# A four-layer graph network on eight cores: DRAM layouts, bias, first tiles, copies and order of the engines

## The chip, the cores and the metric

The kernel runs on the 8 cores of one Trainium2 chip. Each core takes two of sixteen graphs and runs the same program; nothing is sent between cores. The metric is the device time in microseconds of the slowest core. Engines are TensorE (PE), VectorE (DVE), ScalarE (ACT), GpSimd (POOL) and SyncE (SP), which issues all DMAs.

## The reference, cut to what matters

For each graph x is 512x256 and adj is 512x512, of 0 and 1, symmetric and with ones on the diagonal. Four layers follow each other.

```
# layer 0: 8 heads of 32, pre-norm transformer block with an edge bias
nx = ln(x, ln1);  q, k, v = nx @ wq + bq, nx @ wk + bk, nx @ wv + bv
bias = where(adj > 0, 0.1 * adj * adj, -inf)
x1 = x + softmax(q @ k.T / sqrt(32) + bias) @ v @ wo + bo
x  = x1 + gelu(ln(x1, ln2) @ w1 + b1) @ w2 + b2
# layer 1: 8 heads, masked attention;  x = ln(x + attention(x, adj == 0 masked) @ Wo + bo)
# layer 2: the same with one head of 256
# layer 3: mean of x over the neighbours of each of four labels, then gates
out = relu(agg @ Wd.T + bd)
r = sigmoid(out @ Wri.T + bri + x @ Wrh.T + brh);  z = sigmoid(... Wzi, Wzh)
n = tanh(out @ Wni.T + bni + r * (x @ Wnh.T + bnh))
x = ln((1 - z) * n + z * x)
```

## The kernel before

A matrix product is made of float32 parts: `product` (L301, L302, L303) multiplies a high part by a high part, a high by a low and a low by a high, and a step that writes an activation therefore comes in pairs, `hi` (a copy with rounding) and `lo` (the difference).

The program has two phases with a barrier between them (L274). The encoder phase has four passes: `@0` and `@1` are layer 0 of the core's graphs 0 and 1, `@2` and `@3` are layer 1 of the same graphs. It also makes layer 2 of graph 0. The graph phase makes layer 2 of graph 1 and layer 3 of both.

A pass has 32 attention tiles of 128 rows by 512 columns, one for each of 8 heads and 4 row blocks. For each tile TensorE makes `score` (L711), VectorE `row` (L1071: add the bias, scale, take the minimum), ScalarE `exp` (L887), TensorE `turn` (four transposes, L718), VectorE or ScalarE `copy` (L1079 or L893), and for each four tiles TensorE makes a `mix` (L731). There are 3 banks for scores (`SCORES`), 4 buffers of probabilities (`PROBS`) and 2 banks for turns. Scores need the `stack` of a head: q and k parts, gathered by four DMAs for each head (L600), 16 for each half of the heads (`stack0` and `stack1`). `place` says which head and row block a tile is:

```python
def place(i):
    return i // (NT * GH), i // GH % NT, i % GH
```

Other steps: `qk`, `v` and `project` are the products around the attention; `up` and `down` are the MLP, with `hi` on GpSimd (L685) and `lo` on VectorE (L1137); `res` (L633) and `addb2` (L637) add bias vectors to the residual on GpSimd; `mlpw`, `nextsplit`, `thirdsplit` and `latesplit` split weights there. `firstw.4` and `firstw.5` load w1 and w2, 1 MB each; `nextw` loads weights of layer 1 into the place of layer 0's, once q and k (`qk.3@1`) or v of graph 1 are done. `warm` are matmuls on an identity whose results nobody reads (L704).

The bias of layer 0 is made from adj by four steps for each graph: `mask` (L1150, VectorE), `noedge` (L1154, VectorE, the mask of the later layers), `square` (ScalarE), and four `edge` (L1159, VectorE).

In the graph phase `count` and `mean` (L1654) make the averages over the labels, `gatebias` (L1624) adds two pairs of bias vectors of 128x2, and at the end come the products of the gates (`gate`), `reset` (L1665), `candin`, `change` and `new` (L1670, L1675, L1679) on VectorE, `keep` (L1373) on GpSimd, the transposes `turnn` (L1508), and the layer norm `stats3`, `centre` and `norm3` (L1698).

The order of all steps is written out by hand, one string for each engine and phase, in `ORDERS`; an engine works through its string (`steps_of`), and waits at each step for what it needs. An entry `kind.i@g` is a step, its number and its pass or graph.

Of the kernel before, what the change touches and what calls it, by code (L numbers as in the profile page):

```python
# [71 lines left out]

def steps_of(orders, engine):

    for step in orders[engine].split():
# [8 lines left out]
            warm.0@0 turna.0@0 turna.1@0 warm.1@0 qk.0@0 qk.1@0 warm.2@0 v.0@0 v.1@0 qk.2@0 qk.3@0 turna.0@1 warm.3@0  # L84
            score.0@0 score.1@0 turna.1@1 warm.4@0 score.2@0 turn.0@0 turn.1@0 v.0@1 score.3@0 score.4@0 score.5@0
            turn.2@0 v.1@1 turn.3@0 score.6@0 score.7@0 turn.4@0 score.8@0 turn.5@0 score.9@0 mix.0@0 score.10@0
            turn.6@0 turn.7@0 qk.0@1 turn.8@0 score.11@0 score.12@0 turn.9@0 mix.1@0 score.13@0 turn.10@0 score.14@0
            score.15@0 turn.11@0 score.16@0 turn.12@0 qk.1@1 turn.13@0 score.17@0 score.18@0 turn.14@0 turn.15@0
# [5 lines left out]
            score.9@1 turn.4@1 project.0@0 project.1@0 mix.0@1 score.10@1 turn.5@1 turn.6@1 score.11@1 score.12@1
            turn.7@1 turn.8@1 score.13@1 turnb.0@0 turnb.1@0 turn.9@1 turn.10@1 mix.1@1 score.14@1 score.15@1
            turn.11@1 score.16@1 turn.12@1 up.0@0 turn.13@1 score.17@1 up.1@0 turn.14@1 score.18@1 up.2@0 up.3@0
            up.4@0 up.5@0 turn.15@1 mix.2@1 mix.3@1 score.19@1 score.20@1 turn.16@1 down.0@0 turn.17@1 down.1@0 up.6@0
            score.21@1 turn.18@1 turn.19@1 up.7@0 score.22@1 score.23@1 mix.4@1 score.24@1 turn.20@1 score.25@1
# [1649 lines left out]
```

## Time and profile before

| | us |
|---|---|
| median of 3 runs (lowest to highest) | 414.59 (414.18 to 414.65) |
| the profiled execution | 413.71 |
| its span, core 0 | 411.9 |
| spans of cores 0 to 7 | 411.9, 405.3, 409.6, 405.6, 406.3, 410.7, 411.1, 405.3 |

The rows further on are of this profiled execution. The span of a core goes from its first to its last instruction. Rows give start and duration in us, the engine, the line, the operation with its output and inputs, and in brackets how long the engine had been idle and what ended the wait. The time of the kernel is that of the slowest core, which is core 0 here.

### The profile page before, as it was taken

Reading aid. Unit: us, or ns where it says so; the run is one execution under the profiler, and the core shown is the slowest. Engines: PE = TensorE matmul, PEld = TensorE weight load, DVE = VectorE, ACT = ScalarE, POOL = GpSimd, SP = SyncE. Lnnn points to the kernel's source line nnn. Section 1 sums busy time; section 2 is a strip of 40 time slices with the busy share of each in tenths; the row PEclk is TensorE's granted clock in tenths of the full one; section 3 lists DMA queues with packets and bytes.
Section 4 is the critical chain, followed back from the end, with each engine's and each line's share of the span. In section 5 each row is a group of like instructions: output and inputs, shape, how many; then the busy total and the mean of one; then the engine's idle time right before and its main releaser. Section 6 shows DMA issues by size and latency. Waiting matters only on the chain. (4 is left out here: it accounts for less than half of the span.)

```text
span 411.9 us, 9038 instructions; the slowest of 8 cores (405.3 to 411.9 us)
## 1 busy us (share of the span) xinstructions
PE 383.2 (93%) x3274; PEld 331.6 (80%) x3274; DVE 302.4 (73%) x688; ACT 250.5 (61%) x512; POOL 90.8 (22%) x93
## 2 busy tenths in 40 slices
PE   7999997999999999999999999996989999999961
PEld 6888886778998878789889888984978988888851
DVE  3899987896477697775779978877476885355595
ACT  2489997878977678976888878752323241312120
POOL 1100191056710012552600110011085100021031
PEclk9999999999999999999999999999899999999995
DMA  6897957800000685020365500000780000000011
GB/s 177 242 203 184 230 132 155 221 1 2 2 2 2 154 206 128 2 77 28 77 143 128 119 2 0 3 2 2 186 275 0 2 0 2 2 0 2 0 52 51
DMA packets 21899, 32.85 MB, mean 80 GB/s; under 512 B 2784, under 2 KB 10464, under 8 KB 21856
## 3 DMA queue, kind: packets, MB, share of 16 engines
q1 hardware_dynamic: 21856, 32.28, 31.2%
q8 instruction: 27, 0.44, 0.4%
q14 instruction: 16, 0.13, 0.1%
HBM read 14.44 MB, written 1.05 MB: 38 GB/s over the span
## 5 line engine op out<-in xcount | busy, mean ns | idle before, releaser
L887 ACT ACTIVATE encoder_prob<-encoder_prob,encoder_low 128x512 f32<-128x512 f32 x128 | 91.4, 718 | 5.3 <-DVE encoder_low L1071 4.7
L718 PE MATMUL encoder_turn_bank<-shared_ident,encoder_prob 128*128 128x128 f32 x512 | 74.3, 276 | 1.2 <-ACT encoder_prob L887 0.6
L718 PEld LDWEIGHTS encoder_turn_bank<-shared_ident,encoder_prob 128*128 128x128 f32 x512 | 60.4, 141 | 12.6 <-issue 3.6
L893 ACT ACTIVATE encoder_probT<-encoder_turn_bank 128x512 f32<-128x512 f32 x80 | 47.0, 592 | 21.5 <-PE encoder_turn_bank L718 20.4
L711 PE MATMUL encoder_score_bank<-encoder_stack 128*128 128x512 f32 x128 | 52.6, 450 | 3.0 <-DMA encoder_stack<-shared_parts 2.2
L1071 DVE CUSTOM_DVE_ANT_0 encoder_prob<-encoder_score_bank,shared_bias_arrived 128x512 f32<-128x512 f32 x64 | 42.3, 684 | 9.2 <-PE encoder_turn_bank L718 4.8
L1071 DVE CUSTOM_DVE_ANT_0 encoder_prob<-encoder_score_bank,shared_no_edge 128x512 f32<-128x512 f32 x64 | 42.6, 683 | 6.7 <-PE encoder_turn_bank L718 3.6
L1079 DVE COPY encoder_probT<-encoder_turn_bank 128x512 f32<-128x512 f32 x48 | 32.9, 685 | 4.8 <-PE encoder_turn_bank L718 4.7
L731 PE MATMUL encoder_mix_bank<-encoder_probT,encoder_value 128*32 128x128 f32 x1024 | 33.8, 275 | 0.0
L731 PEld LDWEIGHTS encoder_mix_bank<-encoder_probT,encoder_value 128*32 128x32 f32 x1024 | 26.3, 109 | 5.6 <-issue 5.2
L711 PEld LDWEIGHTS encoder_score_bank<-encoder_stack 128*128 128x128 f32 x128 | 22.6, 190 | 8.1 <-DMA encoder_stack<-shared_parts 2.7
L887 ACT ACTIVATION_READ_ACCUMULATOR encoder_prob<-encoder_prob,encoder_low 128x1 f32 x128 | 24.6, 192 | 0.0
L608 POOL TENSOR_SCALAR encoder_veps<-encoder_mean_var 128x4 f32<-128x4 f32 x6 | 1.5, 253 | 97.6 <-DVE encoder_mean_var L1045 97.6
L1137 DVE TENSOR_TENSOR encoder_hidden<-shared_gelu,encoder_hidden 128x512 fp32r<-128x512 f32 x16 | 16.1, 1029 | 5.9 <-POOL encoder_hidden L685 5.9
L301 PE MATMUL encoder_dense<-shared_w2h,encoder_hidden 128*128 128x256 f32 x64 | 18.5, 289 | 1.0 <-issue 1.0
L303 PE MATMUL encoder_dense<-shared_w2l,encoder_hidden 128*128 128x256 f32 x64 | 18.0, 282 | 0.0
L302 PE MATMUL encoder_dense<-shared_w2h,encoder_hidden 128*128 128x256 f32 x64 | 18.0, 281 | 0.0
L1373 POOL TENSOR_TENSOR shared_xres<-shared_xres,graph_prob 128x512 f32<-128x512 f32 x4 | 6.5, 1634 | 49.2 <-ACT graph_prob L1559 49.2
L1471 PE MATMUL graph_bank<-shared_feats,graph_probT 128*128 128x258 f32 x64 | 15.5, 286 | 2.0 <-DVE shared_bias_arrived L1654 2.0
L685 POOL CAST encoder_hidden<-shared_gelu 128x512 fp32r<-128x512 f32 x16 | 10.2, 651 | 30.9 <-ACT shared_gelu L958 20.9
L1550 ACT ACTIVATE graph_mapped_hi<-graph_bank 128x512 fp32r<-128x512 f32 x8 | 4.7, 599 | 20.2 <-PE graph_bank L303 20.2
L704 PE MATMUL encoder_mix_bank<-shared_ident 128*128 128x128 f32 x112 | 15.5, 299 | 1.6 <-POOL shared_ident L619 1.6
(373 smaller groups left out, 1058.0 us busy)
## 6 DMA issues: line engine op xcount, KB each, us to landing
encoder_stack<-shared_parts SPq DMA_DIRECT2D x64, 128.0 KB, 2.4
encoder_stack<-shared_adj SPq DMA_DIRECT2D x48, 128.0 KB, 3.2
encoder_stack<-encoder_hidden SPq DMA_DIRECT2D x16, 128.0 KB, 3.3
shared_xres<-x SPq DMA_DIRECT2D x4, 256.0 KB, 4.1
shared_gelu<-adj SPq DMA_DIRECT2D x1, 1024.0 KB, 11.3
...
```

The lines of the kernel that those rows point to most:

```text
L301: pe.matmul(out, lh, rh, start=first, stop=False)
L302: pe.matmul(out, ll, rh, start=False, stop=False)
L303: return pe.matmul(out, lh, rl, start=False, stop=last)
L704: pe.matmul(mix_bank[:, 0, 0:P], ident[:], ident[:], start=True, stop=True)
L711: pe.matmul(score_bank[:, n % SCORES], stack[b][:, 0, h, q * P:(q + 1) * P], stack[b][:, 1, h], start=True, stop=True).then_inc(scores, 1)
L718: mm = pe.transpose(turn_bank[:, n % 2, b * P:(b + 1) * P], prob[:, n % PROBS, b * P:(b + 1) * P], ident[:])
L731: mm = pe.matmul(mix_bank[HD * h:HD * (h + 1), 0, q * P:(q + 1) * P], value[s][:, t, HD * (GH * b + h):HD * (GH * b + h + 1)], probT[:, qu ...
L887: act.activation(prob[:, n % PROBS], prob[:, n % PROBS], ACT.Exp, bias=low[s][:, column(i):column(i) + 1], scale=-1.0, accum_out=total[s][ ...
L893: act.activation(probT[:, n // GH % 2, n % GH], turn_bank[:, n % 2], ACT.Copy)\
L1071: dve.tensor_tensor_reduce(prob[:, n % PROBS], score_bank[:, n % SCORES], (bias if g < GRAPHS else no_edge)[s][:, q], -HEAD_SCALE, 3e38, A ...
L1079: dve.tensor_copy(probT[:, n // GH % 2, n % GH], turn_bank[:, n % 2]).then_inc(copied_dve, 1)
L1137: dve.tensor_tensor(hidden[:, 1, i % 4], gelu[:, i % 4], hidden[:, 0, i % 4].bitcast(F32), ALU.subtract).then_inc(hid_lo.of(g), 1)
```

## The change

It has five parts. First, the layouts: x, adj, its transpose and all weights are cut into tiles on the host, so that what a partition gets of a tensor lies in one piece in DRAM, and out is written the same way. Second, the bias: `mask` is gone; `steep` on ScalarE makes 2^90 (adj − 1/2), and `edge` takes the minimum of that and of 0.1 adj² instead of the sum; `noedge` goes to GpSimd and is made from the square. Third, the first eight tiles of pass 0 take two row blocks of each head in turn, where they took four heads of a row block. Fourth, a copy is free between VectorE and ScalarE: each of the two turn banks has its own semaphore, and the order says who copies. `raw` may be done by VectorE, too. Fifth, a new order for all engines.

```diff
-def copied_by_dve(n):
-    return n % TILES * 2 // 5 != (n % TILES + 1) * 2 // 5
...
-def rows(ap):
-    return ap.rearrange("(t p) n -> p t n", p=P)
+def tiled(a):
+    return np.ascontiguousarray(a.reshape(-1, P, a.shape[-1]).transpose(1, 0, 2))
...
-        copied_dve, copied_act = ph.sem("copied_dve"), ph.sem("copied_act")
+        copied = [ph.sem(f"copied{n}") for n in range(2)]
...
-        def place(i):
+        def place(i, g):
+            if g == 0 and i < 2 * GH:
+                return 0, i % 2, i // 2
             return i // (NT * GH), i // GH % NT, i % GH
...
         def wait_copied(eng, n):
+            eng.wait_ge(copied[n % 2], n // 2 + 1)
...
-                        sp.dma_start(shared.adj_of[g], rows(a["adj"][g])).then_inc(adj_loaded.of(g), 16)
+                        sp.dma_start(shared.adj_of[g], a["adj"][g]).then_inc(adj_loaded.of(g), 16)
...
+                    elif k == "noedge":
+                        adj_squared.wait(pool, g, 1)
+                        pool.tensor_scalar(no_edge[g][:], shared.adj_of[g].bitcast(F32), 0.0, MASKED, ALU.is_equal, ALU.mult)\
+                            .then_inc(no_edge_made.of(g), 1)
...
+                    elif k == "steep":
+                        adj_loaded.wait(act, g, 16)
+                        act.activation(bias[g][:], shared.adj_of[g], ACT.Copy, scale=STEEP, bias=-STEEP / 2)\
+                            .then_inc(bias_made.of(g), 1)
                     elif k == "square":
-                        bias_made.wait(act, g, 1)
-                        no_edge_made.wait(act, g, 1)
...
+                    elif k == "raw":
+                        dve.wait_ge(mixed, TILES // GH * g + NT * (i + 1))
+                        mix_lo.wait(dve, g - 1, i + 1)
+                        dve.tensor_copy(raw[:, i], mix_bank[:, 0]).then_inc(mix_raw, 1)
...
-                    elif k == "mask":
-                        adj_loaded.wait(dve, g, 16)
-                        dve.tensor_scalar(bias[s][:], shared.adj_of[g], 0.0, MASKED, ALU.is_le, ALU.mult)\
-                            .then_inc(bias_made.of(g), 1)
...
-                                                 scalar=0.1 / HEAD_SCALE, in1=bias[s][:, i], op0=ALU.mult, op1=ALU.add)\
+                                                 scalar=0.1 / HEAD_SCALE, in1=bias[s][:, i], op0=ALU.mult, op1=ALU.min)\
...
         "pool": """
-            rstd2.0@1 hi.0@1 hi.1@1 hi.2@1 hi.3@1 res.0@2 addb2.0@1 hi.4@1 hi.5@1 nextsplit.3@2 hi.6@1 hi.7@1
...
+            hi.6@0 hi.7@0 rstd2.0@1 res.0@2 addb2.0@1 hi.0@1 hi.1@1 hi.2@1 hi.3@1 hi.4@1 hi.5@1 hi.6@1 hi.7@1
```

The last lines stand for the tables; in them `warm.0` and `warm.1` also move ahead of the first transposes `turna.0@0`, and on GpSimd `noedge.0@0`, `mlpw.0`, `noedge.0@1` and `res.0@1` follow `res.0@0`. Three places show how the order moves instructions.

The first is SyncE's queue between the second half of the stacks of pass 0 (`encoder_stack1<-encoder_hidden`) and those of pass 1. Before:

```order
L600 DMA encoder_stack1<-encoder_hidden 32x2x512 x8
L565 DMA shared_w1l_arrived<-L0_gnn_w1 128x2x1024
L565 DMA shared_w2l_arrived<-L0_gnn_w2 128x8x256
L600 DMA encoder_stack0<-shared_parts 32x2x512 x16
L600 DMA encoder_stack1<-shared_adj 32x2x512 x4
L575 DMA encoder_wvl_arrived<-L1_gnn_Wv 128x2x256
L600 DMA encoder_stack1<-shared_adj 32x2x512 x4
L575 DMA encoder_wql_arrived<-L1_gnn_Wq 128x2x256
```

After (`shared_w1l_arrived<-L0_gnn_w1` stands further up now, ahead of `encoder_stack1<-encoder_hidden`):

```order
L604 DMA encoder_stack1<-encoder_hidden 32x2x512 x8
L566 DMA encoder_rows0<-rows0 128x512
L584 DMA shared_adj_arrived<-rows1 128x1024
L604 DMA encoder_stack0<-shared_parts 32x2x512 x8
L579 DMA encoder_wql_arrived<-L1_gnn_Wq 128x512
L604 DMA encoder_stack0<-shared_parts 32x2x512 x8
L579 DMA encoder_wkl_arrived<-L1_gnn_Wk 128x512
L569 DMA shared_w2l_arrived<-L0_gnn_w2 128x2048
L604 DMA encoder_stack1<-shared_adj 32x2x512 x16
```

Of the stacks of pass 1 (`encoder_stack0<-shared_parts`) the load of Wq of layer 1, `nextw.0@2`, now stands between heads 0, 1 and heads 2, 3, and the load of w2 stands behind all four instead of ahead of them.

The second is VectorE at the start of the graph phase. `shared_columns` of 128x2 is `gatebias`, L1654 (L1663 after) is `mean`, `late_wdl` is `wdlo`. Before:

```order
L1633 TENSOR_SCALAR graph_probT0<-shared_adj_arrived 128x2048 x2
L1583 TENSOR_TENSOR graph_value1<-graph_bank1,graph_value1 128x512
L1579 TENSOR_TENSOR shared_w1l<-graph_bank1,shared_w1h 128x512
L1572 TENSOR_TENSOR late_wdl<-late_wdl_arrived,late_wdh 128x1024
L1594 ISA graph_prob1,graph_low1<-graph_bank1,shared_no_edge1 128x512
L1594 ISA graph_low1 128x1
L1644 TENSOR_SCALAR graph_count0<-graph_bank0 128x4
L1646 RECIPROCAL graph_count0<-graph_count0 128x4
L1654 SCALAR_TENSOR_TENSOR shared_bias0_arrived<-graph_bank0,graph_count0,late_rows2 128x256
L1624 TENSOR_TENSOR shared_columns<-shared_columns 128x2 x2
L1583 TENSOR_TENSOR graph_value1<-graph_bank1,graph_value1 128x512
L1654 SCALAR_TENSOR_TENSOR shared_bias0_arrived<-graph_bank0,graph_count0,late_rows2 128x256 x3
```

After:

```order
L1584 TENSOR_TENSOR shared_w2l<-graph_bank1,shared_w2l 128x512
L1633 TENSOR_TENSOR shared_columns<-shared_columns 128x2 x2
L1584 TENSOR_TENSOR shared_w2l<-graph_bank1,shared_w2l 128x512
L1588 TENSOR_TENSOR shared_w1l<-graph_bank1,shared_w1h 128x512
L1642 TENSOR_SCALAR graph_probT0<-shared_adj_arrived 128x2048 x2
L1592 TENSOR_TENSOR graph_value1<-graph_bank1,graph_value1 128x512
L1588 TENSOR_TENSOR shared_w1l<-graph_bank1,shared_w1h 128x512
L1592 TENSOR_TENSOR graph_value1<-graph_bank1,graph_value1 128x512
L1653 TENSOR_SCALAR graph_count0<-graph_bank0 128x4
L1655 RECIPROCAL graph_count0<-graph_count0 128x4
L1663 SCALAR_TENSOR_TENSOR shared_bias0_arrived<-graph_bank0,graph_count0,late_rows2 128x256 x2
```

`gatebias` moved from behind the first `mean` to the second place of the phase; `wdlo` moved behind the second row.

The third is VectorE at the end, where graph 0 has the names with 0 and graph 1 those with 1. Before:

```order
L1692 SCALAR_TENSOR_TENSOR shared_bias0_arrived<-graph_bank0,graph_mean_var0,late_rows2 128x256 x2
L1684 BN_STATS graph_stat0<-graph_bank0 128x6 x2
L1687 BN_AGGR graph_mean_var0<-graph_stat0 128x2 x2
L1692 SCALAR_TENSOR_TENSOR shared_bias0_arrived<-graph_bank0,graph_mean_var0,late_rows2 128x256 x2
L1698 SCALAR_TENSOR_TENSOR shared_bias0_arrived<-shared_bias0_arrived,graph_rstd0,late_rows2 128x256 x4
L1665 SCALAR_TENSOR_TENSOR graph_prob1<-graph_bank1,shared_columns,graph_prob1 128x512
L1675 SCALAR_TENSOR_TENSOR graph_prob1<-graph_prob1,shared_bias0_arrived 128x512
L1670 SCALAR_TENSOR_TENSOR shared_bias0_arrived<-graph_bank1,shared_columns,graph_prob1 128x512
L1679 TENSOR_TENSOR graph_prob1<-shared_xres1,graph_prob1 128x512
L1675 SCALAR_TENSOR_TENSOR graph_prob1<-graph_prob1,shared_bias0_arrived 128x512
```

After:

```order
L1693 BN_STATS graph_stat0<-graph_bank0 128x6 x2
L1696 BN_AGGR graph_mean_var0<-graph_stat0 128x2 x2
L1701 SCALAR_TENSOR_TENSOR shared_bias0_arrived<-graph_bank0,graph_mean_var0,late_rows2 128x256 x4
L1707 SCALAR_TENSOR_TENSOR shared_bias0_arrived<-shared_bias0_arrived,graph_rstd0,late_rows2 128x256 x2
L1684 SCALAR_TENSOR_TENSOR graph_prob1<-graph_prob1,shared_bias0_arrived 128x512
L1674 SCALAR_TENSOR_TENSOR graph_prob1<-graph_bank1,shared_columns,graph_prob1 128x512
L1688 TENSOR_TENSOR graph_prob1<-shared_xres1,graph_prob1 128x512
L1679 SCALAR_TENSOR_TENSOR shared_bias0_arrived<-graph_bank1,shared_columns,graph_prob1 128x512
L1684 SCALAR_TENSOR_TENSOR graph_prob1<-graph_prob1,shared_bias0_arrived 128x512
L1688 TENSOR_TENSOR graph_prob1<-shared_xres1,graph_prob1 128x512
L1707 SCALAR_TENSOR_TENSOR shared_bias0_arrived<-shared_bias0_arrived,graph_rstd0,late_rows2 128x256 x2
```

Of the four operations of `norm3` of graph 0 (L1698, L1707 after) two now stand behind all of graph 1's candidate.

## Rows read from the trace of the kernel before

**Rows 1.** Page, part 1: busy us, share of the span, instructions.
```profile
PE 383.2 (93%) x3274; PEld 331.6 (80%) x3274; DVE 302.4 (73%) x688; ACT 250.5 (61%) x512; POOL 90.8 (22%) x93
```

**Rows 2.** View of the cores: span and mean clock.
```profile
core 0: 411.9 us, clock 0.979
core 1: 405.3 us, clock 0.987
...
core 6: 411.1 us, clock 0.979
```

**Rows 3.** Waits of TensorE, core 0: us in total, times, longest.
```profile
PE graph_bank L1508 <- DVE graph_prob L1679: 4.0, 1, 4.0
...
PE encoder_score_bank L711 <- DMA encoder_stack<-shared_parts: 2.2, 2, 2.1
PE graph_bank L1471 <- DVE shared_bias_arrived L1654: 2.0, 1, 2.0
...
PE encoder_dense L301 <- issue: 1.0, 1, 1.0
```

**Rows 4.** Windows, core 0: busy us of each engine, clock, DMA share, GB/s.
```profile
26.00:60.00 34.00, 33.69 (x341) 28.18 (x343) 32.31 (x80) 33.07 (x79) 9.70 (x6) 1.00 0.80 188
60.00:72.00 12.00, 9.93 (x131) 8.15 (x122) 8.15 (x22) 9.30 (x21) 2.86 (x2) 0.93 0.69 148
...
100.00:286.00 186.00, 181.68 (x1787) 157.68 (x1785) 144.44 (x334) 144.05 (x298) 41.25 (x43) 1.00 0.25 59
```

**Rows 5.** The same windows, core 1.
```profile
60.00:72.00 12.00, 12.00 (x163) 9.91 (x160) 10.09 (x26) 11.76 (x27) 1.21 (x1) 1.00 0.68 161
```

**Rows 6.** Timeline of TensorE, core 0, 64 to 72 us: start, us, [idle before].
```profile
69.53 0.50 PE L711 MATMUL encoder_score_bank<-encoder_stack 128*128 128x512 f32 x1 [2.07 <-DMA encoder_stack<-shared_parts]
```

**Rows 7.** Timeline of SyncE's issues, core 0, 52 to 72 us.
```profile
54.00 11.76 SPq L600 DMA_DIRECT2D encoder_stack<-shared_parts  x16
```

**Rows 8.** Windows at 70 and 72 us, core 0.
```profile
70.00:72.00 2.00, 2.00 (x14) 2.00 (x13) 1.28 (x3) 1.29 (x3) 0.00 (x0) 0.59 0.88 166
72.00:74.00 2.00, 2.00 (x10) 1.75 (x8) 0.81 (x3) 2.00 (x6) 0.00 (x0) 0.55 0.90 245
```

**Rows 9.** L1624: VectorE and GpSimd timelines of core 0, its line on core 1.
```profile
303.06 2.31 DVE L1624 TENSOR_TENSOR shared_columns<-shared_columns 128x2 f32<-128x2 f32 x2
...
302.41 2.39 POOL L1350 TENSOR_TENSOR shared_xres<-shared_xres,late_rows 128x1024 f32<-128x1024 f32 x1
...
L1624 DVE TENSOR_TENSOR shared_columns<-shared_columns x2: 147/276/405, 298.2 to 298.5; 128x2 f32<-128x2 f32 x2
```

**Rows 10.** Timelines of VectorE and GpSimd, core 0, at 165 us.
```profile
165.45 2.61 DVE L1137 TENSOR_TENSOR encoder_hidden<-shared_gelu,encoder_hidden 128x512 fp32r<-128x512 f32 x1
...
165.12 2.39 POOL L633 TENSOR_TENSOR shared_xres<-shared_xres,shared_adj_arrived 128x1024 f32<-128x1024 f32 x1
```

**Rows 11.** Timelines of VectorE and TensorE, core 0, the end.
```profile
394.30 3.74 DVE L1698 SCALAR_TENSOR_TENSOR shared_bias_arrived<-shared_bias_arrived,graph_rstd,late_rows 128x256 f32<-128x256 f32 x4 [0.50 <-POOL graph_rstd L1358]
397.95 0.74 DVE L1665 SCALAR_TENSOR_TENSOR graph_prob<-graph_bank,shared_columns,graph_prob 128x512 f32<-128x512 f32 x1
...
402.12 1.97 PE L1508 MATMUL graph_bank<-shared_ident,graph_prob 128*128 128x128 f32 x8 [3.97 <-DVE graph_prob L1679]
```

**Rows 12.** The page's line on DMA packets.
```profile
DMA packets 21899, 32.85 MB, mean 80 GB/s; under 512 B 2784, under 2 KB 10464, under 8 KB 21856
```

**Rows 13.** Timeline of VectorE, core 0, the first 27 us.
```profile
20.93 1.23 DVE L1154 TENSOR_SCALAR shared_no_edge<-shared_adj_arrived 128x2048 bf16<-128x2048 int32 x1 [0.99 <-DMA shared_adj_arrived<-adj]
...
26.63 0.68 DVE L1071 CUSTOM_DVE_ANT_0 encoder_prob<-encoder_score_bank,shared_bias_arrived 128x512 f32<-128x512 f32 x1
```

**Rows 14.** Timeline of TensorE, core 0, the first 14 us.
```profile
1.55 6.16 PE L704 MATMUL encoder_mix_bank<-shared_ident 128*128 128x128 f32 x36 [1.55 <-POOL shared_ident L619]
...
10.18 3.29 PE L704 MATMUL encoder_mix_bank<-shared_ident 128*128 128x128 f32 x28
```

**Rows 15.** Timeline of ScalarE, core 0: the square of graph 0.
```profile
23.33 1.92 ACT L963 ACTIVATE shared_adj_arrived<-shared_adj_arrived 128x2048 f32<-128x2048 int32 x1
```

More of the change, by code:

```diff
@@ L83 @@
         "pe": """
[L84 to L88, printed above, removed]
@@ L94 @@
[L94 to L98, printed above, removed]
@@ L219 @@
+            fhi.1@1 maphi.0@1 maphi.1@1 maphi.2@1 maphi.3@1 agghi.0@0 agghi.1@0 sigmoid.0@0 maphi.4@1 maphi.5@1
+            maphi.6@1 maphi.7@1 sigmoid.1@0 sigmoid.2@0 tanh.0@0 agghi.0@1 sigmoid.3@0 agghi.1@1 tanh.1@0 sigmoid.0@1
+            tanh.0@1 sigmoid.1@1 sigmoid.2@1 sigmoid.3@1 tanh.1@1
         """,
         "dve": """
-            featslo.0@1 featslo.1@1 qlo.0@1 mask.0@0 mask.1@0 vlo.0@1 qlo.1@1 wdlo.0@0 row.0@1 count.0@0 mean.0@0
-            gatebias.0@0 vlo.1@1 mean.1@0 mean.2@0 mean.3@0 row.1@1 copylo.0@1 row.2@1 count.1@0 copylo.1@1 row.3@1
@@ L228 @@
-            count.2@1 mean.8@1 mean.9@1 reset.0@0 candin.0@0 mean.10@1 mean.11@1 count.3@1 mean.12@1 mean.13@1
-            mean.14@1 mean.15@1 agglo.0@1 agglo.1@1 reset.1@0 change.0@0 candin.1@0 change.1@0 new.0@0 new.1@0
-            reset.0@1 candin.0@1 stats3.0@0 centre.0@0 stats3.1@0 centre.1@0 norm3.0@0 norm3.1@0 reset.1@1 change.0@1
-            candin.1@1 new.0@1 change.1@1 new.1@1 stats3.0@1 stats3.1@1 centre.0@1 centre.1@1 norm3.0@1 norm3.1@1
+            featslo.0@1 gatebias.0@0 featslo.1@1 qlo.0@1 mask.0@0 mask.1@0 vlo.0@1 qlo.1@1 vlo.1@1 count.0@0 mean.0@0
@@ new lines @@
+            mean.1@0 row.0@1 mean.2@0 row.1@1 wdlo.0@0 copylo.0@1 mean.3@0 count.1@0 mean.4@0 mask.2@0 row.2@1
+            mean.5@0 row.3@1 mean.6@0 copylo.1@1 inv.0@1 x1.0@1 mask.3@0 mean.7@0 copylo.2@1 x1.1@1 maplo.4@0
+            maplo.5@0 copylo.3@1 x1.2@1 maplo.6@0 maplo.7@0 x1.3@1 stats.0@1 norm.0@1 count.2@0 mean.8@0 mean.9@0
+            mean.10@0 mean.11@0 flo.0@1 flo.1@1 count.3@0 mask.0@1 mean.12@0 mean.13@0 mask.1@1 maplo.0@1 maplo.1@1
+            mean.14@0 maplo.2@1 mean.15@0 maplo.3@1 agglo.0@0 agglo.1@0 count.0@1 mean.0@1 mean.1@1 mask.2@1 mean.2@1
@@ new lines @@
+            mean.3@1 count.1@1 mask.3@1 mean.4@1 mean.5@1 mean.6@1 maplo.4@1 mean.7@1 maplo.5@1 maplo.6@1 maplo.7@1
+            reset.0@0 count.2@1 candin.0@0 mean.8@1 mean.9@1 mean.10@1 change.0@0 mean.11@1 count.3@1 mean.12@1
+            mean.13@1 mean.14@1 mean.15@1 agglo.0@1 agglo.1@1 reset.1@0 candin.1@0 change.1@0 new.0@0 new.1@0
+            reset.0@1 stats3.0@0 candin.0@1 stats3.1@0 centre.0@0 centre.1@0 norm3.0@0 change.0@1 reset.1@1 new.0@1
+            candin.1@1 change.1@1 new.1@1 norm3.1@0 stats3.0@1 stats3.1@1 centre.0@1 centre.1@1 norm3.0@1 norm3.1@1
```

318 lines of the change are left out of this document (160 added, 158 removed).

## The prediction

> **What bounds the kernel now.** I read the page first. TensorE is busy for 93% of the span [rows 1]. TensorE is the bound, so the first question of every edit is whether it removes a wait of TensorE. The view of the cores comes second. The cores run the same program, but core 1 ends at 405.3 us and cores 0 and 6 at 411.9 and 411.1; the eight fall in two groups of four, one near each [rows 2]. The time is that of the slowest, so some 6 us of it are waits that only some of the cores meet. The waits of TensorE on core 0 name them [rows 3]. The windows place them: between 26 and 60 us TensorE is busy for 33.69 of 34.00 us, and VectorE and ScalarE for 32.3 and 33.1; between 60 and 72 us core 0 has only 9.93 of 12 us, where core 1 has 12.00 [rows 4, 5]. The rest of the loss stands at 303 us and at the end.
>
> Wait one. Score 3 of pass 1 waits 2.07 us for a head's stack [rows 6]. SyncE issued that pass's 16 stack transfers from 54.00 us in 11.76 us [rows 7], some 0.74 us each, so the last was issued at 65.76, and score 3 starts at 69.53. The clock then stands at 0.59 and 0.55 in the two windows from 70 to 74 us [rows 8], that is near the lower of the two levels, after the idle stretch.
>
> Wait two. At 303.06 two VectorE additions of 128x2 take 2.31 us together, beside a GpSimd addition of 128x1024 (2.39 us from 302.41), where the same two take 0.147 and 0.405 us on core 1 [rows 9]. The averages behind them come late, and TensorE waits 2.0 us for L1654 [rows 3]. The Trainium skill, page "SBUF — State Buffer", section "SBUF: two separate sides", says that a VectorE operation with two SBUF inputs and a GpSimd operation take a shared port pair as a lock, the loser blocked until the winner's instruction ends; the trace agrees, 2.31 us against 0.55.
>
> Wait three. In the MLP of graph 1 a `lo` step (L1137, two SBUF inputs) takes 2.61 us beside the GpSimd addition of L633 [rows 10], and a second one follows beside that of L637, and TensorE then has the 1.0 us before `down.0@1` [rows 3].
>
> Wait four. At the end TensorE waits 3.97 us for the last candidate. VectorE had started the layer norm of graph 0 at 394.30, stayed in it 3.74 us, and only then, at 397.95, began the second reset product of graph 1 [rows 11].
>
> **The change, part by part.** The profiled execution took 413.71 us for a span of 411.9; it lies 0.9 us under the median of 414.59. Terms are in span; I subtract their sum from the median.
>
> Layouts. The pieces become 2 and 8 KB instead of 1, 2 and 4 KB. What waits for a load in the head is VectorE for the last adjacency, 0.99 us at 20.93 [rows 13], and before it for x. The stacks, which make the later waits, keep their 32x2x512 shape. If the longer pieces bring nothing, 0; if they bring a fifth of the 20.9 us of loading, that is 4 us for the last load, some 1.5 for the first third of them, on which q and k rest. But both `warm.0` and `warm.1` now stand ahead of `turna.0@0`: the 36 records from 1.55 us lasted 6.16 and the 28 from 10.18 lasted 3.29 [rows 14], so TensorE comes to the first transposes at about 1.55 + 6.16 + 3.29 = 11.0 and is through them later than the 10.18 of before. Against that, two weight splits of VectorE that stood between these transposes and q, about 0.7 each as any 128x512 operation (0.68 at 26.63 [rows 13]), now stand ahead of them. 1.8 later and 1.4 back leave q where it is within 0.5. I take the first row near 26 to 27, where it is now. Term 0, bounds −1.5 and +0.7. The Trainium skill, page "DMA: Bandwidth & Descriptors", section "Specifications", asks for transfers of at least 512 B for the line rate; all pieces of x, adj and the weights were above that before, so by it the layouts give nothing, which is my term too; the page of the profile counts 2784 of 21,899 packets under 512 B [rows 12].
>
> Bias. VectorE loses two `mask` and two `noedge` of 128x2048, four operations like the one of 1.23 at 20.93 [rows 13], 4.9 us, all ahead of the first row. ScalarE gains two `steep` of the size of `square`, 1.92 us [rows 15], 3.8 us: one in a gap of ScalarE before 23 us, one in the window where ScalarE already is busy for 33.07 of 34.00 us [rows 4]. GpSimd gains two conversions of 128x2048, which no row has. From below one costs what VectorE takes, 1.23; from above twice the addition of 128x1024, 4.8 us [rows 9]. I take 2.4, since it has one input; GpSimd is busy for 9.70 of 34 us there [rows 4] and hides it. Row 0 stood behind `edge.0` and a `qlo` on VectorE; afterwards it stands behind the norm of graph 1, the same `qlo` and two edges. Net 0, bounds −1 and +1.9 (one steep in full on the path).
>
> Head by head. Six of the first eight scores need fewer heads. TensorE's wait for stacks in all of the program is 2.2 us in two pieces [rows 3], of which 2.07 is wait one. So only 0.1 us is to be gained in the first tiles. Term 0.
>
> Free copies and raws. Four raws move from ScalarE to VectorE. TensorE is the bound in the middle: between 100 and 286 us it is busy for 181.68 of 186 us [rows 4]. A better mix can give only a part of the remaining 4.3 us, of which 1.0 is wait three. Term 0, bounds −1 and +1.5, since the order of 396 steps is also new.
>
> GpSimd in the MLP. `res.0@2` and `addb2.0@1` now stand before `hi.0@1` instead of behind `hi.3@1`, so the block of rows 10 meets no `lo`. −1.0, bounds −1.2 and 0.
>
> Gate bias. `gatebias.0@0` moves from behind `mean.0@0` to the second place of the phase, before any GpSimd addition. Core 0 waited 2.0 [rows 3]. But `wdlo` (128x1024, two SBUF inputs) now stands behind row 1 and may meet the same GpSimd addition; I take back 0.5. Term −1.5, bounds −2.0 and 0.
>
> The end. `norm3.1@0` (two of the four operations of the 3.74 us [rows 11]) moves behind all of graph 1's candidate. Half of the block, 1.9 us, then lies ahead of the second reset product. But this product and the candidate also need the last gate, whose matmul ends at 402.12 − 3.97 = 398.15, when the reset product had just begun (397.95). So only what the rest of the candidate on VectorE comes sooner is gained, about half. The two operations themselves come later, beside the transposes of 1.97 us [rows 11], which hide them. −1.0, bounds −1.9 and +0.4.
>
> The stacks of pass 1. SyncE's row now holds `nextw.0@2` between the heads 0,1 and the heads 2,3: one more issue (0.74 us as the others [rows 7]) and 256 KB ahead of the critical head, and it waits until `qk.3@1` is done, with the issues of heads 2 and 3 queued behind it. That block of q and k stands two tiles earlier in TensorE's order than before, so I take the hold as nothing. In return w2's megabyte left its place before the first stack, and score 3 of pass 1 comes one block of turns later, by 0.9 us. So the head lands about 0.7 later and is needed 0.9 later. The wait stays on some cores; I count −1.0 for it and the clock behind it, between −3.8 (2.07 of wait and 1.7 of clock, since 2 us at 0.59 and 2 at 0.55 give 1.7 us of work less [rows 8]) and +1.5.
>
> New small waits in a new order: +1.0, bounds 0 and +2.
>
> Sum: 0 + 0 + 0 + 0 − 1.0 − 1.5 − 1.0 − 1.0 + 1.0 = −3.5; 414.6 − 3.5 = 411.1 us.
>
> **The rivals.** A, more is gained: the wait of pass 1 goes on all cores, and the clock stays at 1.00. For it speaks that half of the cores live without it today and end like core 1 at 405.3 [rows 2]; with the 1.8 between span and executed time and the 0.9 to the median 408.0, and with the gain at the end on these cores too 407. 405 to 409.
>
> B, little is gained: one core of eight still meets wait one and one of the new waits eats the gate bias; only the tail and the MLP remain, −2.0 + 1.5 = −0.5, 413.5 to 415.
>
> C, the queue holds: `qk.3@1` ends late after all, and `nextw.0@2` keeps SyncE from issuing heads 2 and 3 on every core. Each us of hold beyond the 0.9 of later need goes to all cores. At 3 us of hold 414.6 − 2.5 (the other terms) + 2.1 = 414.2; it would take 4.2 us of hold to come out slower.
>
> D, slower: GpSimd's new work holds VectorE. Between 45 and 58 us GpSimd now runs two conversions, a weight split and two residual additions of about 2.4 us, beside `edge` and `wlo` operations, which read two SBUF inputs like the `lo` of rows 10. That a `lo` of 128x512 took 2.61 there, where 0.68 is usual for the size [rows 13], prices a meeting at 1.9. All three engines are busy for 32.3 to 33.7 of 34 us in that window [rows 4], so VectorE can't make it up. Three meetings of the five operations that stand near: 411.1 + 5.7 = 416.8; from 2.3 meetings on the kernel is slower. Against it: the same operations met GpSimd's weight splits between 26 and 60 us before too (9.70 us busy), and TensorE lost only 0.3 us there. The Trainium skill's lock rule, same page and section, is what would do this: by it each meeting costs up to the whole GpSimd instruction.
>
> **How the numbers follow.** Forecast 0.45, A 0.22, B 0.10, C 0.10, D 0.13. 0.2% of this kernel is 0.8 us, about what a measurement can tell from no change, so the border of faster is 413.8 and that of slower 415.4. Faster: forecast and A but for 0.02, and 0.07 of B, C and D, 0.72. Same: 0.02 and 0.08 of B and C, 0.10. Slower: 0.18, that is nearly all of D and a hold above 4.2. The range of eight in ten leaves out the ends of A below 406.5 and of D above 416: 406.5 to 416. The likeliest case's own range is 409 to 413.
>
> **What would show it.** `gatebias` at 0.6 us or less, in the first 8 us of its phase, and no wait for L1654 of 2 us. `lo` of pass 1 without a 2.6. The last candidate's wait near 3.0 instead of 3.97. First row still at 26 to 27 us, TensorE busy for over 33.5 of 34 us from 26 to 60. At 66 to 71 us a stack wait of 1 to 2 us on some cores. Wrong would be: a first row at 24 us or before (layouts and bias then matter), a wait for stacks on all cores, or cores that lie closer together than 3 us.

## The result: 3.5% slower

The changed kernel takes 429.01 us (425.23 to 429.74, 4 runs), the kernel before beside it 414.38; the ratio is 1.035, 95% interval 1.031 to 1.039. The forecast was 411.1, faster. Each experiment ran beside the kernel before on the same chip, and the chip on which that took 422.47 us granted less clock in the graph phase to every kernel (0.82 from 286 to 400 us on core 0, 0.99 in the rows of before), so the times of `norm_meets_split`, `layouts_alone`, `graph_order_alone` and `clear_and_w1_late` are compared only with that 422.47. The page of the changed kernel, slowest core:

```profile
span 427.4 us, 9037 instructions; the slowest of 8 cores (418.9 to 427.4 us)
...
PE 389.5 (91%) x3274; PEld 335.6 (79%) x3274; DVE 304.7 (71%) x689; ACT 251.8 (59%) x509; POOL 105.3 (25%) x95
...
PEclk9999899696999999999999999999799999999996
...
DMA packets 15755, 32.85 MB, mean 77 GB/s; under 512 B 2784, under 2 KB 2784, under 8 KB 14944
```

The busy time of TensorE rose by 6.3 us over [rows 1] with the same 3274 instructions, and the granted clock falls in more slices. All eight cores are slower than the slowest of [rows 2]. Two of them, core 3 being the slowest:

```profile
core 0: 419.9 us, clock 0.970
...
core 3: 427.4 us, clock 0.963
```

TensorE's waits on core 3 (us in total, times, longest), beside [rows 3]:

```profile
PE encoder_dense L700 <- DVE encoder_norm L1064: 6.2, 2, 5.1
PE encoder_score_bank L720 <- DMA encoder_stack<-shared_parts: 4.9, 3, 2.5
PE graph_bank L1394 <- PEq L270: 4.2, 1, 4.2
PE graph_bank L1517 <- DVE graph_prob L1688: 3.0, 1, 3.0
PE encoder_score_bank L720 <- DMA encoder_stack<-encoder_hidden: 2.7, 2, 2.1
PE encoder_dense L700 <- DVE shared_gelu L1231: 1.8, 1, 1.8
...
PE encoder_turn_bank L727 <- ACT encoder_probT L903: 1.3, 2, 1.1
```

The wait at the end fell from 4.0 to 3.0, and the 2.0 us for L1654 are gone. But TensorE now waits 6.2 us for the norm (one piece of 5.1; the kernel before waited 2.0 for it on core 0), 4.9 and 2.7 us for stacks of pass 1 and pass 0, and 1.8 us for the norm before the last encoder transposes (0.3 before). The wait at the start of the graph phase (L1394) rose from 3.0 to 4.2; it is 3.0 in `graph_order_alone` and 4.2 or more in every version with the new encoder phase, so the new order of the graph phase does not make it, and what does stays open. The windows of core 0, which answer to [rows 4], show where TensorE loses time:

```profile
26.00:60.00 34.00, 31.27 (x306) 25.48 (x304) 31.05 (x75) 29.00 (x68) 11.29 (x4) 1.00 0.62 143
60.00:72.00 12.00, 10.79 (x129) 8.54 (x133) 9.13 (x25) 10.53 (x28) 11.09 (x3) 0.86 0.91 224
72.00:100.00 28.00, 22.60 (x235) 18.37 (x224) 25.87 (x54) 19.18 (x44) 9.86 (x8) 0.88 0.50 124
```

GpSimd's timeline on core 0 holds both causes. L679 is `noedge`, L637 `res`, L660 and L662 the splits of the MLP's weights:

```profile
48.48 2.39 POOL L637 TENSOR_TENSOR shared_xres<-shared_xres,encoder_rows 128x1024 f32<-128x1024 f32 x1 [26.51 <-DMA encoder_rows<-rows]
50.95 7.10 POOL L679 TENSOR_SCALAR shared_no_edge<-shared_adj_arrived 128x2048 bf16<-128x2048 f32 x1
58.12 1.04 POOL L660 CAST shared_w1h<-shared_w1l_arrived 128x1024 fp32r<-128x1024 f32 x1
59.24 2.35 POOL L662 TENSOR_TENSOR shared_w1l<-shared_w1l_arrived,shared_w1h 128x1024 fp32r<-128x1024 f32 x1
61.68 7.10 POOL L679 TENSOR_SCALAR shared_no_edge<-shared_gelu 128x2048 bf16<-128x2048 f32 x1
...
84.98 1.04 POOL L615 TENSOR_TENSOR encoder_rstd<-encoder_veps,shared_power 128x4 f32<-128x4 f32 x1
85.98 1.04 POOL L660 CAST shared_w1h<-shared_w1l_arrived 128x1024 fp32r<-128x1024 f32 x1
87.10 2.36 POOL L662 TENSOR_TENSOR shared_w1l<-shared_w1l_arrived,shared_w1h 128x1024 fp32r<-128x1024 f32 x1
89.39 1.11 POOL L660 CAST shared_w2h<-shared_w2l_arrived 128x1024 fp32r<-128x1024 f32 x1
90.58 2.34 POOL L662 TENSOR_TENSOR shared_w2l<-shared_w2l_arrived,shared_w2h 128x1024 fp32r<-128x1024 f32 x1
```

**Cause one: `noedge` takes 7.10 us on GpSimd**, twice, where my estimate was 2.4 and my upper bound 4.8. Its place matters as well as its length. It stands behind `res.0@0`, which waits for `rows.0`, a load that SyncE now issues at the end of its stacks: GpSimd was idle for 26.51 us before `res.0@0`, though the square that `noedge` reads was finished at 23.1 us on core 0. From 50.95 on, 2.4 us would have ended before SyncE's 54.00 of [rows 7], and 7.10 did not. A version with `noedge.0@0` ahead of `res.0@0` on GpSimd was not run, so how much of the hold the place alone would remove is not shown. Two queues stand behind the first `noedge`, since both write over the adjacency that it reads: ScalarE's `qhi.2@1`,

```profile
ACT shared_adj L991 <- POOL shared_no_edge L679: 3.9, 1, 3.9
```

with TensorE's `turn.22@0` behind it on core 0,

```profile
60.89 1.08 PE L727 MATMUL encoder_turn_bank<-shared_ident,encoder_prob 128*128 128x128 f32 x4 [2.80 <-ACT encoder_probT L903]
```

and SyncE's `loadrows`, with all stacks of pass 1 queued behind it. SyncE's timeline on core 3 (L584 is `loadrows`):

```profile
44.65 0.57 SPq L566 DMA_DIRECT2D encoder_rows<-rows  x1
60.65 0.33 SPq L584 DMA_DIRECT2D shared_adj_arrived<-rows  x1
61.09 5.90 SPq L604 DMA_DIRECT2D encoder_stack<-shared_parts  x8
```

The load of the rows was issued at 44.65, and SyncE then stood until 60.65, when `noedge` had ended on that core; the stacks of pass 1 left 7.2 us later than on the same core of the kernel before (53.93), and score 1 and 2 of pass 1 waited for them. On core 0 they left 4.6 us later (58.57 instead of the 54.00 of [rows 7]), and TensorE waited only 0.3 us for them there.

**Cause two: the norm is held by GpSimd.** VectorE's norm of four times 128x256 takes 6.68 us on core 0, from 86.39, beside the casts and subtractions of 85.98 to 92.92 above; TensorE waits for it:

```profile
86.39 6.68 DVE L1064 TENSOR_SCALAR encoder_norm<-shared_xres,encoder_mean_var,encoder_rstd 128x256 f32<-128x256 f32 x4
```

```profile
93.12 1.97 PE L700 MATMUL encoder_dense<-shared_ident,encoder_norm 128*128 128x128 f32 x8 [5.07 <-DVE encoder_norm L1064]
```

`norm2.0@1` (3.08 us beside `res.0@2`) and `norm3.0@2` (3.41 beside `res.0@3`) are held in the same way. The Trainium skill, page "SBUF — State Buffer", section "SBUF: two separate sides", names two kinds of VectorE operation that take the shared pair: those with two SBUF inputs and those in a two-port mode. I had used only the first. The trace agrees that an operation outside the first kind can be held: the norm has one tensor input and waits for the GpSimd instruction beside it. In which mode it ran, no trace shows.

### The profile page after: what moved, and what is told of

Read it like the earlier page. It is cut to its first block and busy times, and to the rows that moved or that the text cites. A ratio compares the mean times of both kernels' runs of the same rounds, so it can differ in the third digit from the quotient of the medians.

```text
span 427.4 us, 9037 instructions; the slowest of 8 cores (418.9 to 427.4 us)
## 1 busy us (share of the span) xinstructions
PE 389.5 (91%) x3274; PEld 335.6 (79%) x3274; DVE 304.7 (71%) x689; ACT 251.8 (59%) x509; POOL 105.3 (25%) x95
## 2 busy tenths in 40 slices
DMA packets 15755, 32.85 MB, mean 77 GB/s; under 512 B 2784, under 2 KB 2784, under 8 KB 14944
## 5 line engine op out<-in xcount | busy, mean ns | idle before, releaser
L727 PE MATMUL encoder_turn_bank<-shared_ident,encoder_prob 128*128 128x128 f32 x512 | 75.6, 280 | 1.5 <-ACT encoder_probT L903 1.3
L903 ACT ACTIVATE encoder_probT<-encoder_turn_bank 128x512 f32<-128x512 f32 x79 | 46.0, 592 | 23.8 <-PE encoder_turn_bank L727 23.1
L741 PE MATMUL encoder_mix_bank<-encoder_probT,encoder_value 128*32 128x128 f32 x1024 | 36.1, 288 | 0.0
L720 PEld LDWEIGHTS encoder_score_bank<-encoder_stack 128*128 128x128 f32 x128 | 23.1, 194 | 13.5 <-DMA encoder_stack<-shared_parts 7.0
L741 PEld LDWEIGHTS encoder_mix_bank<-encoder_probT,encoder_value 128*32 128x32 f32 x1024 | 28.0, 115 | 6.4 <-issue 6.1
L1382 POOL TENSOR_TENSOR shared_xres<-shared_xres,graph_prob 128x512 f32<-128x512 f32 x4 | 5.2, 1288 | 50.4 <-ACT graph_prob L1568 50.4
L713 PEld LDWEIGHTS encoder_mix_bank<-shared_ident 128*128 128x128 f32 x112 | 15.2, 222 | 1.6 <-POOL shared_ident L623 1.6
L1154 DVE TENSOR_TENSOR encoder_hidden<-shared_gelu,encoder_hidden 128x512 fp32r<-128x512 f32 x16 | 11.4, 714 | 7.0 <-POOL encoder_hidden L694 7.0
L1568 ACT ACTIVATE graph_prob<-graph_bank,shared_columns 128x512 f32<-128x512 f32 x8 | 5.5, 685 | 17.1 <-PE graph_bank L299 17.1
```

The costliest lines, as they stand in the source:

```text
L713: pe.matmul(mix_bank[:, 0, 0:P], ident[:], ident[:], start=True, stop=True)
L720: pe.matmul(score_bank[:, n % SCORES], stack[b][:, 0, h, q * P:(q + 1) * P], stack[b][:, 1, h], start=True, stop=True).then_inc(scores, 1)
L727: mm = pe.transpose(turn_bank[:, n % 2, b * P:(b + 1) * P], prob[:, n % PROBS, b * P:(b + 1) * P], ident[:])
L741: mm = pe.matmul(mix_bank[HD * h:HD * (h + 1), 0, q * P:(q + 1) * P], value[s][:, t, HD * (GH * b + h):HD * (GH * b + h + 1)], probT[:, qu ...
L903: act.activation(probT[:, slot(i, g)[0], slot(i, g)[1]], turn_bank[:, n % 2], ACT.Copy)\
```

## The experiments

Times are medians, the ratio is to the kernel before, run beside it on the same chip, with its 95% interval.

### One cause at a time

**noedge_dve.** In the changed kernel `noedge` goes back to VectorE.

```diff
-res.0@0 noedge.0@0 mlpw.0@0 noedge.0@1 res.0@1        (pool)
+res.0@0 mlpw.0@0 res.0@1
+edge.3@0 noedge.0@0 ... edge.3@1 noedge.0@1           (dve)
```

> The changed kernel with noedge moved from GpSimd back to VectorE (behind edge 3 of each graph), nothing else. Theory N: the conversion of 7.10 us on GpSimd holds ScalarE's qhi.2@1 and SyncE's loadrows, so stacks of pass 1 come late. Then TensorE's 2.80 us before turn.22@0 goes, the stacks of pass 1 are issued near 54 us instead of 58 to 61, and 4 to 8 us come back: 421 to 425 us. The 5.07 us before turnb.0@0 stays. Rival R: only GpSimd work beside the layer norms costs; then this gives under 2 us, 427 to 429. Rival S: the late stacks come from the order of SyncE's queue alone (w1 ahead of the second half); then stack waits of core 3's size (2.1 and 2.5 us) remain on some cores.

Measured: 423.2 us, ratio 1.0244 (1.020 to 1.029), so 4.4 us of the 14.6 come back. On core 3 the stacks start at 53.26 instead of 61.09, TensorE's longest wait for a copy of ScalarE is 0.4 us, and the norm is held as in the changed kernel:

```profile
53.26 5.08 SPq L604 DMA_DIRECT2D encoder_stack<-shared_parts  x8
```

```profile
PE encoder_dense L695 <- DVE encoder_norm L1059: 7.0, 2, 5.0
```

Theory N is borne out in place and in size. Rival R falls as the only cause. Of rival S something stays: cores 1, 2, 5 and 7 still waited 2.0 to 2.6 us for stacks of pass 0, behind the megabyte of w1; no core of the kernel before waited for them.

**pool_clear.** In the changed kernel nothing of GpSimd stands beside the three norms.

```diff
-res.0@1 rstd2.0@0 mlpw.1@0 mlpw.2@0 nextsplit.0@2 ... addb2.0@0
+res.0@1 mlpw.1@0 rstd2.0@0 addb2.0@0 mlpw.2@0 nextsplit.0@2
-rstd2.0@1 res.0@2 addb2.0@1
+rstd2.0@1 addb2.0@1 res.0@2
-rstd2.0@2 res2.0@2 ones.0@2 rstd3.0@2 res.0@3
+res.0@3 rstd2.0@2 res2.0@2 ones.0@2 rstd3.0@2
```

> The changed kernel with GpSimd's string re-ordered: mlpw.1 ahead of rstd2.0@0, addb2.0@0 right behind it and mlpw.2 behind that, addb2.0@1 ahead of res.0@2, res.0@3 ahead of rstd2.0@2. No GpSimd work then stands beside the three norms of VectorE that took 6.68, 3.08 and 3.41 us. Theory R (a GpSimd operation holds VectorE's one-input norm of 128x256): the norms fall to 1.35 us, TensorE's waits before turnb.0@0, turnb.0@1 and turnout.0@2 (5.07, 2.01, 1.76) fall to about 0.4 each, 7 to 8 us come back: 420 to 422. Rival (the norm was slow for another reason, a late rstd or the clock): the three waits stay, 428 to 429.

Measured: 416.18 us, ratio 1.0088 (1.006 to 1.011): 10.9 us of 14.6 come back, more than the 7 to 8 expected. The norm of pass 0, ns (min, median, max):

```profile
L1064 DVE TENSOR_SCALAR encoder_norm<-shared_xres,encoder_mean_var,encoder_rstd x4: 405/408/409, 91.1 to 92.1; 128x256 f32<-128x256 f32 x4
```

0.4 us each instead of up to 2.5, though it stands in the same place of VectorE's order. The three waits of the expectation are 8.8 us; the rest of the gain fits the clock: between 72 and 100 us it was 0.88 on core 0 above and is 1.00 here, with TensorE busy for 27.44 us instead of 22.60:

```profile
72.00:100.00 28.00, 27.44 (x254) 22.39 (x250) 25.22 (x63) 25.05 (x53) 13.18 (x13) 1.00 0.48 116
```

So a 5 us idle of TensorE cost 5 us, and some work behind it ran at a lower clock.

**both_undone.** Both edits.

> Both edits together: noedge on VectorE and GpSimd clear beside the norms. If the two mechanisms are independent the gains add: 4 to 8 and 7 to 8 us, so 413 to 418. What is left over 411 is then the order of SyncE's queue (w1 ahead of the second half of pass 0's stacks, 2 us waits with the clock behind them on some cores). If the stacks' lateness were due to SyncE's order alone, some cores stay at 10 us above the others.

Measured: 410.37 us, ratio 0.9925 (0.990 to 0.995). All of the loss and 3.1 us more is gone; this is faster than before by 0.75%. The windows of core 3 from 60 and 72 us have the full clock and hardly a wait:

```profile
60.00:72.00 12.00, 12.00 (x184) 9.64 (x183) 11.72 (x33) 11.57 (x29) 1.29 (x1) 1.00 0.85 206
72.00:100.00 28.00, 27.45 (x277) 22.60 (x277) 24.28 (x60) 25.32 (x55) 14.46 (x15) 1.00 0.39 87
```

The single gains, 4.4 and 10.9, make 15.3; together they give 17.6. The difference of 2.3 us is within the intervals of the four ratios, so it shows no interplay. One row of this kernel shows that VectorE's own `noedge` is held when it meets GpSimd's addition (3.39 us; 1.22 where nothing runs beside it):

```profile
51.13 3.39 DVE L1163 TENSOR_SCALAR shared_no_edge<-shared_gelu 128x2048 bf16<-128x2048 f32 x1
...
50.65 2.78 POOL L637 TENSOR_TENSOR shared_xres<-shared_xres,encoder_rows 128x1024 f32<-128x1024 f32 x1 [28.44 <-DMA encoder_rows<-rows]
```

**clear_loadrows_late.** As pool_clear, with `loadrows` behind the stacks of pass 1.

```diff
-rows.0@0 loadrows.0@2 stack0.0@1 ... stack1.3@1
+rows.0@0 stack0.0@1 ... stack1.3@1 loadrows.0@2
```

> pool_clear with loadrows behind the stacks of pass 1 in SyncE's string, so that SyncE no longer waits for noedge of graph 0; ScalarE's qhi.2@1 still does. If the late stacks were SyncE's hold alone: stacks of pass 1 issued near 54 us, no stack wait in pass 1, 3 to 4 us below pool_clear's 416.2 (ratio 0.999 to 1.001 instead of 1.009). If ScalarE's hold costs as much by itself, TensorE's 2.8 us before turn.22@0 stays and the ratio is 1.004 to 1.009.

Measured: 412.64 us, ratio 0.9974 (0.995 to 1.000), against 1.0088: 4.7 us lower, more than the 3 to 4 of the first half. The stacks of pass 1 are issued at 54.17 on core 3, as it expected, but seven cores still wait 0.5 to 3.3 us for them. TensorE's wait before `turn.22@0` stays, as the second half expected, but not its ratio:

```profile
42.01 0.57 SPq L565 DMA_DIRECT2D encoder_rows<-rows  x1
54.17 5.06 SPq L603 DMA_DIRECT2D encoder_stack<-shared_parts  x8
...
PE encoder_turn_bank L726 <- ACT encoder_probT L902: 3.1, 2, 2.8
```

So of what `noedge` on GpSimd costs, SyncE's hold is about 4.7 us. The other 2 us, 0.9974 against 0.9925, are most likely ScalarE's hold; this is argued, since `both_undone` also has `noedge` on VectorE and `loadrows` early.

**noedge_one_operation.** In the changed kernel `noedge` makes one operation of two.

```diff
-0.0, MASKED, ALU.is_equal, ALU.mult
+0.0, None, ALU.is_equal
```

> The changed kernel with noedge on GpSimd as one operation (is_equal) instead of two (is_equal, then the product with the mask value); it leaves the mask value out, so layers 1 and 2 are not masked. It prices GpSimd's conversion: if each of the two operations costs, 7.10 us fall to about 3.6; if the pass over 2048 elements with bf16 output costs, they stay near 7.

Measured, one run: 427.42 us, and L679 takes 5.38 us.

```profile
L679 POOL TENSOR_SCALAR shared_no_edge<-shared_adj_arrived x1: 5376/5376/5376, 55.0 to 55.0; 128x2048 bf16<-128x2048 f32 x1
```

It is neither 3.6 nor 7: the second operation costs 1.7 us of the 7.10, the pass itself 5.4. A cast of 128x1024 takes 1.04 (58.12 above), half the elements, so this pass costs more than twice a cast for each element. Whether that is the comparison or the bf16 output is not separated.

### The norm held by a split, provoked in the kernel before

**norm_meets_split.**

```diff
-mlpw.2@0 rstd2.0@0 addb2.0@0
+rstd2.0@0 mlpw.2@0 addb2.0@0
```

> The kernel before with one step moved: mlpw.2 of GpSimd (a cast and a subtraction of 128x1024, 3.5 us) from ahead of rstd2.0@0 to right behind it, so that it runs while VectorE makes the norm of graph 0's block. Theory: the norm's four operations of 0.40 us are held to about 2.5 us where they meet the subtraction, TensorE waits some 2 to 3.5 us more before turnb.0@0, the kernel gets 2 to 3 us slower (416 to 418). Rival: one-input operations are not held, and the slow norm in the changed kernel had to do with its other edits; then no change.

Measured: 426.95 us beside 422.47, 4.5 us slower, by medians alone (three runs lie between 426.12 and 426.95, above the 424.66 that 23 of 24 runs of the kernel before stay within; there is no interval). VectorE's norm, then GpSimd's cast and subtraction of w2, core 2:

```profile
85.05 4.11 DVE L1051 TENSOR_SCALAR encoder_norm<-shared_xres,encoder_mean_var,encoder_rstd 128x256 f32<-128x256 f32 x4
...
84.91 1.04 POOL L656 CAST shared_w2h<-shared_w2l_arrived 128x1024 fp32r<-128x1024 f32 x1
86.03 2.34 POOL L658 TENSOR_TENSOR shared_w2l<-shared_w2l_arrived,shared_w2h 128x1024 fp32r<-128x1024 f32 x1
```

```profile
L1051 DVE TENSOR_SCALAR encoder_norm<-shared_xres,encoder_mean_var,encoder_rstd x4: 399/721/2500, 85.1 to 88.8; 128x256 f32<-128x256 f32 x4
...
  PE encoder_dense L691: 3.2, 1
```

One operation of 0.40 us takes 2.50 until the subtraction ends, at 88.4. TensorE waits 3.2 us, where the kernel before waited 0.4. The slowdown is larger than the 2 to 3 us expected; between 72 and 100 us the clock is 0.92 on this core, where it was 1.00 in the kernel before. The edit moves one step of GpSimd by one place, so the theory stands on both kernels, and the rival falls.

### The other parts of the change, each alone in the kernel before

**layouts_alone.** `rows(...)` out, `tiled` in, everywhere.

> The kernel before with the tiled DRAM layouts of x, adj, weights and out, and no other edit. If the longer pieces do nothing: within 0.5 us of before. If they make the loads faster: the last adjacency arrives 1 us or more sooner and the first row starts sooner than 26 us, but VectorE and ScalarE are full from 26 to 60 us, so at most 1 us of it reaches the end. Packets fall from 21,899 to 15,755 in either case.

Measured: 423.02 us beside 422.47, ratio 0.9991 (0.997 to 1.001). Packets fell to 15,755, and the time is the same.

**graph_order_alone.** The strings of the graph phase.

> The kernel before with the graph phase's strings of the changed one (all engines), the encoder phase as it was. My terms of the forecast for it: gate bias -1.5 and the end -1.0 on the cores that meet them, so about 412. The trace of the changed kernel shows L1517's wait at 3.0 instead of 3.97, no gatebias block, but also a new wait of 1.3 us (L1449) and 4.2 us at the phase's start where it was 3.0; by these the gain is 0 to 1.5 us.

Measured: 422.06 beside 422.47, ratio 0.9990 (0.997 to 1.001). That is at the low end of the 0 to 1.5 us expected and not told from nothing. The new wait of L1440 stands against what the end gained:

```profile
PE graph_bank L1508 <- DVE graph_prob L1679: 3.0, 1, 3.0
PE graph_bank L1385 <- PEq L274: 3.0, 1, 3.0
...
PE graph_bank L1440 <- DVE graph_prob L1616: 1.0, 1, 1.0
```

**res_first_alone** and **addb2_first_alone.**

```diff
-hi.7@0 rstd2.0@1 hi.0@1 hi.1@1 hi.2@1 hi.3@1 res.0@2 addb2.0@1
+hi.7@0 rstd2.0@1 res.0@2 addb2.0@1 hi.0@1 hi.1@1 hi.2@1 hi.3@1          (res_first_alone)
+hi.7@0 rstd2.0@1 addb2.0@1 res.0@2 hi.0@1 hi.1@1 hi.2@1 hi.3@1          (addb2_first_alone)
```

> The kernel before with one edit: res.0@2 and addb2.0@1 of GpSimd right behind rstd2.0@1, in the order that the changed kernel has them. My forecast took -1.0 us for this (no lo of graph 1 held, TensorE's 1.0 us before down.0@1 gone). What the changed kernel's trace showed since: res.0@2 then runs beside the norm of graph 1 and holds it, TensorE waits 1 to 2 us before turnb.0@1. So: 0 to +1 us.

> The same with addb2.0@1 ahead of res.0@2; addb2 waits for the norm, so nothing of GpSimd runs beside it. Theory: norm at 1.6 us in all, TensorE's wait before down.0@1 gone, -1.0 us. Rival: what follows the additions on VectorE (lineb, flob, which have two SBUF inputs) is held instead, and nothing is gained.

Measured: 413.0 and 413.37 beside 413.67, ratios 0.9983 (0.996 to 1.000) and 0.9993 (0.997 to 1.002). In both TensorE's 1.0 us before `down.0@1` is gone. The norm was held in neither (1.38 us). In `res_first_alone` this was the load's doing: `res.0@2` waited 3.92 us for its rows, which SyncE loads later in this kernel, and began at 151.96 on core 0, when the norm of 148.46 was over. In the changed kernel the rows were there, and it began at 156.75, just ahead of the norm. So this run does not test the meeting, and its expectation of 0 to +1 us was missed. What is gained by either is too small to be measured.

### Versions further on

**both_and_sp** has w1 behind the stacks of pass 0, `rows.0` early and `loadrows` late; **clear_and_w1_late** has `noedge.0@1` early, w1 behind `rows.0` and `loadrows` late.

```diff
-stack0.3@0 firstw.4@0 stack1.0@0 stack1.1@0 nextw.2@2 stack1.2@0 stack1.3@0 rows.0@0 loadrows.0@2
+stack0.3@0 stack1.0@0 stack1.1@0 rows.0@0 nextw.2@2 stack1.2@0 stack1.3@0 firstw.4@0          (both_and_sp)
+stack0.3@0 stack1.0@0 stack1.1@0 nextw.2@2 stack1.2@0 stack1.3@0 rows.0@0 firstw.4@0          (clear_and_w1_late)
+edge.1@1 noedge.0@1          (clear_and_w1_late, dve)
```

> As both_undone, and SyncE's string has w1 behind the stacks of pass 0, rows.0@0 behind stack1.1@0, loadrows behind the stacks of pass 1. Theory: no stack wait over 0.5 us in pass 0, stacks of pass 1 issued at once when qlo.1@1 is done; 408 to 412 us, below the kernel before, by the gains that the forecast named at the end and in the MLP. Rival: the new order itself costs some us in the middle; then 414 to 417.

Measured: 410.95 us, ratio 0.9922 (0.988 to 0.996).

> both_undone with noedge of graph 1 on VectorE right behind edge 1, where GpSimd is idle (it took 3.39 us instead of 1.22 beside the residual addition), w1 loaded behind rows.0 instead of ahead of the second half of the stacks of pass 0, and loadrows behind the stacks of pass 1. Expected: 1 to 2 us below both_undone's 410.4, so 408.5 to 409.5, with stack waits in pass 0 gone. If w1's place does not matter: 410.

Measured: 419.72 beside 422.47, ratio 0.9928 (0.990 to 0.995). Neither differs from both_undone's 0.9925. The waits for stacks of pass 0 are gone from all cores in both, so w1's place makes these waits, but the 1 to 2 us that clear_and_w1_late was to gain did not come. In both_and_sp the early `rows.0` brought `res.0@0` to 38.6 us, on core 1, where an `edge` beside it took 2.63 us instead of 0.69; one stall came for another.

## Why the prediction was wrong, step by step

**GpSimd's conversion.** "I take 2.4, since it has one input" failed: 7.10 us, over the upper bound of 4.8. "GpSimd is busy for 9.70 of 34 us there and hides it" failed with it: GpSimd had the time, but the two queues behind it had not. I had looked for what waits for `noedge` as data (the mask of pass 2) and not for what waits to write over the adjacency: `qhi.2@1` and `loadrows`. It cost 4.4 us by `noedge_dve`, where the norms are still held, and 6.7 (4.7 and 2) where they are free; the intervals of the two overlap.

**The stacks of pass 1.** I named `nextw.0@2` as the step that could hold SyncE. The step was `loadrows`, three places ahead of it, which the order excerpt shows as `shared_adj_arrived<-rows1` ahead of the stacks. The forecast counted −1.0 and gave the hold as rival C, with 4.2 us as the point from which it decides; it was 7.2 us on core 3 and 4.6 on core 0, for another reason. The clock fell too: 0.86 on core 0 between 60 and 72 us, but there behind the 2.80 us before `turn.22@0`, ScalarE's hold, and not behind a stack. The forecast also gave nothing for w1 ahead of the second half of pass 0's stacks; TensorE waited up to 2.7 us for these (core 3), though taking the waits away brought no time.

**GpSimd beside VectorE.** Rival D was the right mechanism in the wrong place. It had 0.13, and it looked at `edge` and `wlo` between 45 and 58 us. On core 0 these ended at 45.9 and GpSimd's block began only at 48.48, so they never met; they ran at their usual length. The norms were left out because they have one tensor input. The price of a meeting, 1.9 us, was near (2.5 instead of 0.4, 2.1), and three norms paid it, 10.9 us by `pool_clear`. The norm of pass 0 had two full ones and a part of two more, 5.3 us longer in all.

**GpSimd in the MLP, −1.0.** The `lo` no longer take 2.6 us, and the wait before `down.0@1` is gone, but alone it gives −0.7 and −0.3 us within intervals of about 1 us, and in the changed kernel `res.0@2` moved onto `norm2.0@1`, which cost up to 2.0.

**Gate bias, −1.5, and the end, −1.0.** Both steps are right in the trace: L1633 takes 0.15 us each, L1517's wait is 3.0.

```profile
L1633 DVE TENSOR_TENSOR shared_columns<-shared_columns x2: 149/152/154, 307.0 to 307.0; 128x2 f32<-128x2 f32 x2
```

As terms of the sum they were too large: the whole graph phase's order gives −0.4 us (−1.4 to +0.6, at the lower clock of that chip), as a new wait of 1.0 to 1.3 us for L1616 (L1625 after) stands against them.

**Layouts, 0**: right, −0.4 us (−1.2 to +0.4). **Head**: the first row at 26.24, as forecast. TensorE's first score came sooner, at 23.45 on core 0 instead of 25.83, but the first row stands behind the norm of graph 1, `qlo` and two `edge` on VectorE:

```profile
23.72 0.68 DVE L1168 SCALAR_TENSOR_TENSOR shared_bias_arrived<-shared_adj_arrived,shared_bias_arrived 128x512 f32<-128x512 f32 x1
...
26.24 0.68 DVE L1084 CUSTOM_DVE_ANT_0 encoder_prob<-encoder_score_bank,shared_bias_arrived 128x512 f32<-128x512 f32 x1
```

**Head by head, 0**: of the first eight scores five, not six, need fewer heads; nothing hangs on it.

**Rival A, B**: not seen. With both causes taken out the kernel gives 410.4, so these two steps made it slower. That this lies near the forecast of 411.1 is in part luck, since the gate bias, the end and the MLP were each counted too large. Which of the remaining parts gives the 3.1 us under before is not isolated: layouts, the graph phase and the MLP's order give at most 1.5 together by their medians.
